# Prefill issued by GpSimd, expert choice moved behind the row maxima, expert weights prepared in the last image, and the expert loop by pairs of pages with rings of 36

## The edit

- The fills of `slots_dram` are issued by GpSimd after the first image's `rstd`, in 18 DMAs of 18 pages in two halves, and no longer by ScalarE in 27 of 12 pages.
- `choose_top`, `choose_index` and `choose_hits` of the image before run after the maxima are sent, ahead of `place`; `rank` follows `turn(0, 0)`. Their scratch lies in `R` and no longer in `Z`, so SP and not ScalarE waits for the slots. The scatters count on three semaphores by thirds of the tokens.
- Keys and values are loaded and the keys centred in the last image, into the memory of `X0`, `xn` and `xc`.
- In the page loop TensorE and ScalarE go by pairs of pages; the ring of results has 36 places (12 before), that of pages loaded 36 (12 before), four banks hold results (two before); the load of an image's results is spread over the next round of SP's list.

```diff
-    UN = 12
+    UN = 36
+    FILLS = -(-NPAGE // TPB)
...
         ident = ctx.enter_context(nc.sbuf_tensor("ident", [P, P], F32))
 
+        XN, KN = CH * NT, CH * E * HID
+        three_at = ctx.enter_context(nc.sbuf_tensor("three_at", [P, 3 * XN], F32))
+        keys_sb = three_at[:, 0:KN].rearrange("p (c e h) -> p c e h", c=CH, h=HID)
+        vals_sb = three_at[:, XN:XN + E * C].rearrange("p (e c) -> p e c", c=C)
+        mean_of = three_at[:, 3 * XN - P:3 * XN]
...
+        X0, xn, xc = (three_at[:, k * XN:(k + 1) * XN].rearrange("p (c t) -> p c t", c=CH) for k in range(3))
+        X = [X0, sb("X1", [P, CH, NT])[:]]
...
-        gate_at = Z[:, 0, :].rearrange("p (m t e) -> p m t e", t=TPB, e=E)
+        gate_at = R[:].rearrange("p (m t e) -> p m t e", t=TPB, e=E)
...
+
+                sp.wait_ge(z_part[1], B * NJ)
+                for c in range(CH):
+                    sp.dma_start(keys_sb[:, c], keys[:, c * P:(c + 1) * P, :].rearrange("e p h -> p e h")).then_inc(keys_loaded, 16)
+                sp.dma_start(vals_sb[0:HID], values.rearrange("e h d -> h e d")).then_inc(vals_loaded, 16)
...
+            iota(x2t[:, :, C], [[1, TPB]], base=NA, channel_multiplier=TPB, **small).then_inc(tails_set, 1)
...
-                            in_=x2t[:, t, :], in_offset=None).then_inc(row_sent, 16)
+                            in_=x2t[:, t, :], in_offset=None).then_inc(row_sent[t // THIRD], 16)
+
+            def prefill():
+                pool.wait_ge(tails_set, 2)
+                pool.wait_ge(x_loaded[1], 16)
+                for half in range(2):
+                    if half:
+                        pool.wait_ge(prefilled, 16 * (FILLS // 2))
+                        iota(x2t[:, :, C], [[1, TPB]], base=NA + TPB * PAGE, channel_multiplier=TPB, **small).then_inc(tails_set, 1)
+                        pool.wait_ge(tails_set, 3)
+                    for f in range(half, FILLS, 2):
+                        pool.dma_start(slots_d[f * TPB * PAGE:(f + 1) * TPB * PAGE, :].rearrange("(p g) n -> p (g n)", p=P),
+                                       x2t[:].rearrange("p g n -> p (g n)")).then_inc(prefilled, 16)
...
                 nc.gpsimd.tensor_tensor(sv[0][:, 3, :], sv[0][:, 2, :], mhalf[:], ALU.pow).then_inc(rstd_ready, 1)
+                if not both:
+                    prefill()
...
                 last.then_inc(max_turned, 1)
-                if both:
-                    rank(i - 1)
 
                 pe.wait_ge(nm_in, i * 32 + 32)
...
                 pe.wait_ge(xc_ready, i + 1)
                 turn(0, 0)
                 if both:
-
+                    rank(i - 1)
+                turn(0, 1)
+                if both:
                     pe.wait_ge(rank_used, i)
...
+                pe.wait_ge(x2_kept, B * HALF)
+                pe.wait_ge(keys_zeroed, 2)
+                pe.wait_ge(keys_loaded, 16 * CH)
+                for k in range(4):
+                    for c in range(CH):
+                        last = nc.tensor.matmul(bank[(k + 4) % 6][:], mean_of, keys_sb[:, c, k * E // 4:(k + 1) * E // 4, :],
+                                                start=(c == 0), stop=(c == CH - 1))
+                    last.then_inc(keys_meant, 1)
                 rank(i)
...
-            act.wait_ge(tails_set, 2)
             act.wait_ge(w_loaded, NW)
-            for p in range(2):
-                act.wait_ge(x_loaded[p], 16)
-            for g in range(0, NPAGE, UN):
-                act.dma_start(slots_d[g * PAGE:(g + UN) * PAGE, :].rearrange("(p g) n -> p (g n)", p=P),
-                              x2t[:, 0:UN, :].rearrange("p g n -> p (g n)")).then_inc(prefilled, 16)
...
-                else:
-                    act.wait_ge(row_sent, i * SENT)
                 for k in range(HALF):
+                    if k % 3 == 0 and not (isinstance(i, int) and i == 0):
+                        act.wait_ge(row_sent[k // 3], i * SENT)
                     act.wait_ge(x2_turned, i * HALF + k + 1)
...
                 keep(0, 0)
-                if both:
-
-                    act.wait_ge(slot_ready, i)
+                keep(0, 1)
                 act.wait_ge(sums_ready, i * 2 + 2)
...
-                    if both and n == 3:
-                        choose_top(i - 1, g)
-                    if both and n == 4:
-                        choose_index(i - 1, g)
...
                     line_max(k)
-                    if both and k == NCH - 1:
-                        choose_hits(i - 1, g)
...
                 stt(NM[:, 1].bitcast(F32R), MX[:], -1.0, NM[:, 0], ALU.mult, ALU.subtract).then_inc(nm_ready, 1)
                 if both:
+                    choose_top(i - 1, g)
+                    choose_index(i - 1, g)
+                    choose_hits(i - 1, g)
                     place(i - 1, g)
...
                 g = Steps(dve, gate_step, i * GSTEPS)
+                nc.vector.memset(mean_of, 1.0 / C).then_inc(keys_zeroed, 1)
+                nc.vector.memset(vals_sb[HID:P], 0.0).then_inc(keys_zeroed, 1)
                 project(i, p)
...
                 place(i, g)
+                for k in range(4):
+                    dve.wait_ge(keys_meant, k + 1)
+                    for c in range(CH):
+                        v = keys_sb[:, c, k * E // 4:(k + 1) * E // 4, :]
+                        last = tt(v, v, bank[(k + 4) % 6][:].rearrange("p (e h) -> p e h", h=HID), ALU.subtract)
+                    last.then_inc(keys_centred, 1)
                 next_tokens(i, g)
...
         RING = UN // PG
-        XR = 4
+        RIN = NT // PAGE * TOPK // PG
+        XP = 3
+        AHEAD = 3
...
             def turn(j, pages, b):
...
+                for q in range(pages // PG):
+                    if not (isinstance(j, int) and j == 0):
+                        sp.wait_ge(y_kept, (j - 1) * RP + (q * PG + PG))
                         sp.sem_inc(sp_passed, 1)
                     d = slots_d[bass.ds(j * (RP * PAGE) + q * PG * PAGE, PG * PAGE), :]
...
+                    sp.dma_start(pages_in[:, q], d.rearrange("(p g) n -> p g n", p=P)).then_inc(pages_loaded[q], 16)
+                    if b is not None and q < CK:
+                        if q == 0:
+                            all_sent(j - 1)
+                        load_chunk(b, q, isinstance(b, int) and b == 0)
+
+            turn(0, RP, None)
+            turn(1, RP, None)
+            turn(2, RP, None)
+            turn(3, RP, 0)
+            with sp.Fori(4, ROUNDS - 1) as j:
+                turn(j, RP, j - 3)
+            turn(ROUNDS - 1, NPAGE - RP * (ROUNDS - 1), ROUNDS - 4)
+            all_sent(ROUNDS - 1)
+            for c in range(CK):
...
+            def transpose(j, k):
+
+                if k % 2 == 0:
+                    pe.wait_ge(pages_loaded[k // 2 % RIN], (j + k // (RP // 2)) * 16 + 16)
+                for h in range(2):
+                    for c in range(CH):
+                        last = nc.tensor.transpose(bank[k % 2][:, (h * CH + c) * P:(h * CH + c + 1) * P],
+                                                   pages_in[:, k // 2 % RIN, k % 2 * 2 + h, c * P:(c + 1) * P], ident[:])
                 last.then_inc(page_turned, 1)
...
+            def up(j, k):
+
+                pe.wait_ge(page_kept, j * (RP // 2) + (k + 1))
+                for h in range(2):
+                    for c in range(CH):
+                        last = nc.tensor.matmul(bank[2 + k % 2][:, h * P:(h + 1) * P], key[:, k % (RP // 2) % XP, h, c:c + 2, :],
+                                                xT[:, k % (RP // 2) % XP, h, c, :], start=(c == 0), stop=(c == CH - 1))
...
+            def down(j, k, es):
+
+                pe.wait_ge(hT_kept, j * (RP // 2) + (k + 1))
+                for h in range(2):
+                    if k >= 2 or not (isinstance(j, int) and j == 0):
+                        pe.wait_ge(y_kept, j * RP + (2 * k + h - 3))
+                    nc.tensor.matmul(bank[4 + (2 * k + h) % 4][:, 0:C], hT[:, k % XP, h, :], vals_sb[:, bass.ds(es[h], 1), :],
+                                     start=True, stop=True).then_inc(y_ready, 1)
...
+            def keep_pages(j, k, es):
+
+                for h in range(2):
+                    nc.scalar.copy(key[:, k % (RP // 2) % XP, h, 0:CH],
+                                   keys_sb[:, :, bass.ds(es[h], 1), :].rearrange("p c o h -> p c (o h)"))
+                act.wait_ge(page_turned, j * (RP // 2) + (k + 1))
+                nc.scalar.copy(xT[:, k % (RP // 2) % XP], bank[k % 2][:].rearrange("p (h c t) -> p h c t", h=2, c=CH)).then_inc(page_kept, 1)
...
+            def keep_hidden(j, k):
+
+                act.wait_ge(hid_ready, j * (RP // 2) + (k + 1))
+                nc.scalar.activation(hT[0:HID, k % (RP // 2) % XP], bank[2 + k % 2][0:HID, 0:2 * P].rearrange("p (h t) -> p h t", h=2),
+                                     ACT.Relu).then_inc(hT_kept, 1)
...
```

More of the change, by code:

```diff
@@ L213, in build @@
         prefilled = sem("prefilled")
-        row_sent = sem("row_sent")
+        row_sent = [sem(f"row_sent{q}") for q in range(3)]
```

(119 more changed lines are left out.)

19 lines of the change are left out of this document (4 added, 15 removed).

## The program it belongs to

```python
x = x + attention(_ln_c(x))            # q, k, v by 1x1 convolutions
    energy_H = jnp.einsum('bchw,bcjw->bhwj', q, k)
    energy_W = jnp.einsum('bchw,bchj->bhwj', q, k)
    att = jax.nn.softmax(jnp.concatenate([energy_H, energy_W], axis=-1), axis=-1)
    out_H = jnp.einsum('bcjw,bhwj->bchw', v, att_H)
    out_W = jnp.einsum('bchj,bhwj->bchw', v, att_W)
    return gamma[0] * (out_H + out_W)
t = _to_tokens(x); t = t + ffn(_ln_t(t))
    sel = jax.nn.sigmoid(xt @ expert_sel.T)
    sel_val, sel_idx = jax.lax.top_k(sel, 2)
    h = jax.nn.relu(jnp.einsum('td,edh->teh', xt, keys))      # 32 experts, 256 -> 64
    out = jnp.einsum('teh,te,ehv->tv', h, w, values)          # 64 -> 256
```

## Where the time went without the edit

| | |
|---|---|
| time, median of 3 runs | 1689.66 us (1688.88 to 1692.69) |
| the profiled execution | 1695.9 us, span 1694.2 us |
| images 1 to 6, one each | about 125 us |
| second phase begins | 1190.6 us |
| PE / DVE / ACT / POOL busy | 76% / 52% / 40% / 39% |
| scatters of tokens, L342 | 288, 987 ns each |
| scatters of results, L1093 | 320, 967 ns each |
| 18 MAX8 of a choice (L778) | 1.77 us |
| 18 indices of a choice (L785) | from 501.75 to 504.73 us |
| hits of a choice (L789 to L794) | 508.69 to 511.11 us |
| DMA engines' share and rate, 1380 to 1500 us | 0.91, 320 GB/s |

### One profiled run, no edit

The page is one execution under the profiler, slowest core; times in us unless marked ns, Lnnn a source line. Parts: engine busy times, 40 slices in busy tenths (PEclk is TensorE's granted clock), DMA queues, the critical chain, the costliest instruction groups (busy, mean ns, idle before and its releaser), DMA issues. The chain is left out here.

```text
span 1694.2 us, 28647 instructions
## 1 busy us (share of the span) xinstructions
PE 1283.1 (76%) x9604; PEld 1103.2 (65%) x9605; DVE 882.0 (52%) x2584; ACT 678.3 (40%) x1619; POOL 661.4 (39%) x655
## 2 busy tenths in 40 slices
PE   4027978978969978969979979940499888888882
PEld 3017858858858758858858858730388777777772
DVE  4031485584584485584585584550454544545553
ACT  0043354354264254363354354300165555555551
POOL 4000012513513412513512512617177766657663
PEclk9566997987988997997987987955799999999996
DMA  5992011211212211211211201202666988889898
GB/s 199 423 421 103 29 56 46 99 57 62 83 57 71 76 56 41 105 57 51 94 56 47 99 1 62 83 10 104 160 209 216 335 303 300 324 309 341 309 322 312
DMA packets 68562, 257.88 MB, mean 152 GB/s; under 512 B 15440, under 2 KB 19888, under 8 KB 61872
## 3 DMA queue, kind: packets, MB, share of 16 engines
q1 hardware_dynamic: 28464, 114.04, 20.9%
q0 software_dynamic: 29184, 80.32, 12.7%
q10 hardware_dynamic: 10800, 62.01, 8.9%
HBM read 113.51 MB, written 142.66 MB: 151 GB/s over the span
## 5 line engine op out<-in xcount | busy, mean ns | idle before, releaser
L342 POOL DMA_INDIRECT slots_dram<-x2t,slot x288 | 284.3, 987 | 490.8 <-DVE slot L842 397.9
L1093 POOL DMA_INDIRECT y_dram<-ybuf,y_to x320 | 309.6, 967 | 178.9 <-DVE ybuf L1222 104.0
L1222 DVE SCALAR_TENSOR_TENSOR ybuf<-bank,weight,pages_in 128x256 f32<-128x256 f32 x320 | 152.1, 482 | 173.0 <-PE bank L1132 172.9
L1132 PE MATMUL bank<-vals_sb,hT 128*128 x640 | 204.3, 402 | 39.9 <-DVE ybuf L1222 18.2
L1123 PEld LDWEIGHTS bank<-xT,key 128*128 128x128 f32 x1280 | 199.4, 197 | 18.0 <-ACT xT L1159 0.5
L1123 PE MATMUL bank<-xT,key 128*128 128x128 f32 x1280 | 200.5, 281 | 0.2 <-ACT xT L1159 0.2
L490 PE MATMUL bank<-QK 98*96 98x96 f32 x384 | 67.2, 331 | 159.1 <-DVE QK L906 142.7
L564 PE MATMUL bank<-PT,XT 96*128 96x96 f32 x1536 | 182.5, 274 | 0.0
L564 PEld LDWEIGHTS bank<-PT,XT 96*128 96x128 f32 x1536 | 177.9, 192 | 0.0
L490 PEld LDWEIGHTS bank<-QK 98*96 98x96 f32 x384 | 57.0, 237 | 184.7 <-issue 103.2
L1164 ACT ACTIVATE hT<-bank 64x128 f32<-64x128 f32 x320 | 86.4, 270 | 151.2 <-PE bank L1123 149.4
(11 more groups left out here) (170 smaller groups left out, 2123.3 us busy)
## 6 DMA issues: line engine op xcount, KB each, us to landing
slots_dram<-x2t ACTq DMA_DIRECT2D x27, 1560.0 KB, 37.0
pages_in<-slots_dram SPq DMA_DIRECT2D x80, 520.0 KB
y_in<-y_dram SPq DMA_DIRECT2D x48, 768.0 KB, 8.4
XB<-in_x SPq DMA_DIRECT2D x8, 2304.0 KB, 8.3
out_dram<-o_out ACTq DMA_DIRECT2D x48, 384.0 KB, 4.4
R<-rsum_row SPq DMA_DIRECT2D x8, 1152.0 KB, 6.6
y_dram<-ybuf,y_to POOLq DMA_INDIRECT x320
slots_dram<-x2t,slot POOLq DMA_INDIRECT x288
```

The lines of the kernel that those rows point to most:

```text
L342: nc.gpsimd.indirect_dma_start(out=slots_d, out_offset=bass.IndirectOffsetOnAxis(ap=slot[:, t, k:k + 1], axis=0), in_=x2t[:, t, :], in_off ...
L1093: nc.gpsimd.indirect_dma_start(out=y_d, out_offset=bass.IndirectOffsetOnAxis(ap=y_to[:, u % UN:u % UN + 1], axis=0), in_=ybuf[:, u % UN, : ...
L1132: nc.tensor.matmul(bank[6 + u % 2][:, 0:C], hT[:, u % XR, :], vals_sb[:, bass.ds(e, 1), :], start=True, stop=True).then_inc(y_ready, 1)
L1222: stt(ybuf[:, u % UN, :], bank[6 + u % 2][:, 0:C], weight[:, r, u % PG:u % PG + 1], pages_in[:, r, u % PG, 0:C], ALU.mult, ALU.add).then_i ...
```

## A guess before measuring

Three bounds: ScalarE's prefill in the first image, VectorE's scoring stage in later images, and the second phase's start and page loop. Gains 49 + 24 - 1 + 17 + 28 = 117 us gave 1572 us, range 1540 to 1603.

## Timing with the edit

Change in run time: -5.8%.

The changed kernel takes 1593.49 us (median of 3 runs, 1590.85 to 1594.26) against 1689.66 us: ratio 0.9423, 95% interval 0.9398 to 0.9448. The profiled execution took 1594.26 us, its span is 1592.5 us. The forecast of 1572 us was 21 us too low; its range holds the time.

The account below looks back on a forecast made before the run.

Parts of the forecast that it names:

- this gain at 49 us: First image: GpSimd instead of ScalarE issues the fills, ending VectorE's 64.72 us idle; about 49 us gained.
- 64.7 less 12: First image: VectorE's idle time of 64.72 us, less 12 us for two HBM round trips queued behind the fills.
- From the start of the second phase to its first result: Between the phases: with keys and values in place only a page load and first steps remain; about 17 us gained.
- Loop over the pages: Page loop: 425 us from first scatter to last instead of 448, 23 us, up to 20 more; 28 counted.
- the bound by GpSimd: Page loop: GpSimd's 320 scatters, 404 us, become the bound, with the DMA engines, 90% busy so far, close by.
- both rings: Page loop: larger rings remove the waits for page loads and for landed scatters; no separate sizes given.
- pairs save nothing more: Page loop: going by pairs of pages adds no saving to the 23 us counted.
- Expert choice and ranks moved behind the sending of the row maxima: Scoring stage of the seven later images: choice leaves it, ranks stand ahead of the sums; 3.5 us an image, 24 us.
- 7 less 4: Seven later images: about 7 us of VectorE saved before the maxima go out, about 4 us lost to rank matmuls.
- Memset of the values in the last image: Last image: the moved memset costs VectorE 7 us, nearly all hidden by TensorE's four banks; 1 us lost.
- From the last image's slots to the second phase: End of the first phase, last image's slots to the second phase: no change counted, 0 us.

## Review

### Why the prediction was right in direction and too low by 21 us

The main cause of the gain is that ScalarE no longer issues the fills of the slots ahead of its work for the first image. Before, it was held 69.8 us and VectorE stood 64.7 us behind it; after, the first projection starts 53.7 us earlier, more than half of the 101.7 us between the two spans. With the fills alone put back on ScalarE the kernel took 1639.71 us instead of 1593.49. In that run 19.3 of the 61.9 us that ScalarE stood were issuing and 42.6 a wait for the first nine fills to land, so it shows the cost of computing behind the fills, not that of 18 issues. The prediction had this gain at 49 us, with 12 us for the first image's round trips through HBM behind the fills; its own figures, 64.7 less 12, give 52.7. The stretch took 8.5 us more, and all of that is the first round trip, that of the row maxima, and what follows it up to the sums. The Trainium skill, "DMA: Bandwidth & Descriptors", section "SWDGE vs HWDGE vs iDMA", says that a DMA engine takes turns between the queues of GpSimd's DMAs and those of the others. The trace agrees in so far as the image's transfers got through beside the fills, at 19.3 us for a round trip that takes 5.4 in the later images.

- **From the start of the second phase to its first result, predicted 17 us shorter, measured 21.0.** Right in the mechanism, and 4 us too low: with keys and values loaded and centred in the last image the first result comes 9.3 us after the phase begins, not 30.3.
- **Loop over the pages, predicted 28 us shorter, measured 31.0.** The waits that larger rings were to remove are gone, and the bound by GpSimd is borne out by its idle times, though no run tried it: it issues a scatter every 1.265 us in 288 of 319 intervals, 417.6 us from the first to the last, and stands idle for more than 0.35 us only twice. The prediction spoke of both rings as if alike. With the ring of results alone at 12 places the loop took 427.9 us. With the ring of loaded pages at 12 places and SP's old order of loads it took 531.2 us, against 448.7 in the kernel before: the pairs of pages would be a loss without the pages loaded well ahead. That "pairs save nothing more" wasn't tried.
- **Expert choice and ranks moved behind the sending of the row maxima, predicted 3.5 us an image and 24 us in all, measured 0.95 and 6.7.** This is the step that failed. The prediction's own terms, 7 less 4, give 3 us an image and 21 in all. The saving ahead of the maxima was 5.8 us, not 7. The cost between the maxima's return and the sums was counted as the rank matmuls alone, about 4 us. It was 6.9 us, and 0.4 us more in the round trip; 2.2 us came back by the projection, since transposes had moved ahead too. The term that was left out is TensorE's clock: with the ranks gone from the round trip it did nothing there, was granted 0.50, and took 7.9 us for 48 matmuls that had taken 6.0 us on average, 1.9 of the 6.9 us. With six idle matmuls put into that gap the kernel took 1581.29 us, 12 us less. With choice and ranks put back to their old places it took 1599.83 us, 6 us more. Why the saving ahead of the maxima was 1.2 us short stays open.
- **Memset of the values in the last image, predicted 1 us lost, measured 7.8 for the whole piece.** Mis-sized. The prediction let TensorE's four free banks hide 7 us. But VectorE ended its normalising 2.6 us after the projection had begun, came to the memset after a further 1.76 us of issue, and was free only at 1032.0 us, 11.5 us after the projection's start; the four banks last TensorE 5.35 us. It then stood for 6.94 us, and the remaining 32 of the projection's 48 rows in the trace took 0.417 us each, at a granted 0.79, against 0.326 in a projection without the wait. With the memset and its neighbour behind the gate statistics the kernel took 1586.14 us, 7 us less.
- **From the last image's slots to the second phase, predicted unchanged, 2.9 us longer.** The scatters themselves take as long as before (44.4 and 44.3 us from the first start to the last). The phase begins 11.0 and not 8.2 us after the last of them starts, and no run shows why.

That the time fell inside the range is in part luck. In the account of the two spans three pieces (the late choice 17.3 us, the memset's piece 6.8, the start of the second phase 2.9) make 27.0 us less than forecast. The first image, the first result and the loop brought 11.7 us more than forecast. The remaining 5 to 6 us lie between the spans and the medians.

On the clock the Trainium skill, "TensorE: Matmul & The Clock Gate", section "What's actually happening", has the sentence "the default state is throttled, and activity releases the throttle"; the trace agrees for the idle case: behind a round trip without matmuls the 48 matmuls were granted 0.50 in every image. Behind one with matmuls in it the grant varies. In the third image it was 0.72 in the kernel before, 0.74 with the six idle matmuls and 0.56 with the ranks put back, behind 2.4, 2.8 and 3.3 us of matmuls; in the fourth and the seventh image with the idle matmuls it was 0.50 all the same. In the kernel before, the 48 matmuls took 5.3 to 6.9 us.

### What to carry to other kernels

An engine that issues a long row of large DMAs can be held by it: ScalarE needed 69.8 us for 27 of them in one row, while GpSimd issued nine larger ones in 5.0 us. A wait for such DMAs to land holds the engine as well (42.6 us with the fills put back). So give both to an engine that has nothing to do then, and look at who computes first. When work is moved out of a wait to shorten the chain elsewhere, ask what the engine did in that wait: on TensorE the work was hidden and kept the clock up besides (48 matmuls behind it took 6.0 us on average with the work there and 7.9 without). A deeper pipeline (pairs) takes places out of the ring that feeds it, so size the ring and the reach together: with the pairs but a ring of 12 loaded pages (and the old order of loads) this kernel took 1704.08 us, slower than the kernel before on the same chip (1690.28).

### What was not expected of the hardware

Six matmuls of no use made the kernel 12 us faster (1593.49 to 1581.29 us). A wait of 6.9 us that TensorE suffered in the last projection cost about 10: it had been granted 1.00 up to the wait, 0.67 on average in it, and 0.79 behind it, where the remaining rows took 0.417 us each and not 0.326. The 27 fills that ScalarE issued in one row took it at most 1.3 us each up to the twelfth, and mostly 3.3 and twice 9.0 us behind it. And GpSimd's indirect scatters of 128 rows keep their pace of 1.265 us with the DMA engines at 0.93 to 0.95 busy, with 30 exceptions in 320 (one at 1395.5 us took 1.63 us, not 0.96).
